# A graph network block on one core: another order of the opening on all engines, and own products by halves of the weights

**Profiler page.** One profiled execution on the slowest core, in us unless ns is written; L12 is line 12 of the kernel. 1 busy time (PEld: TensorE's weight loads), 2 busy tenths in 40 slices (PEclk: granted clock), 3 DMA queues, 4 the chain that ended last, 5 costly groups with the idle time before them and its releaser, 6 DMA issues.

```text
span 386.2 us, 6925 instructions
## 1 busy us (share of the span) xinstructions
PE 362.5 (94%) x2272; PEld 325.4 (84%) x2272; DVE 297.2 (77%) x784; ACT 258.2 (67%) x577; POOL 170.8 (44%) x190
## 2 busy tenths in 40 slices
PE   4758999999999999999999999999999999999993
PEld 4647989898998989898998989898998979888972
DVE  5697898689695978689695978689695978466655
ACT  3678985868497676868496676868497766562242
POOL 2774777437251825337251825337251724141000
PEclk9788999999999999999999999999999999999998
DMA  8512002020030303020020303020020000000001
GB/s 282 190 67 84 0 3 84 0 90 21 13 99 0 110 0 112 1 81 29 16 93 0 109 0 109 0 81 28 28 83 2 27 3 30 0 28 2 27 2 54
DMA packets 9963, 19.16 MB, mean 50 GB/s; under 512 B 1104, under 2 KB 1616, under 8 KB 9808
## 3 DMA queue, kind: packets, MB, share of 16 engines
q1 hardware_dynamic: 9648, 18.36, 13.9%
q10 hardware_dynamic: 288, 0.47, 0.4%
HBM read 14.62 MB, written 4.19 MB: 49 GB/s over the span
## 4 chain that ended last, share of the span: by engine, by line
PE 71%; DVE 16%; ACT 5%; issue 3%; DMA 2%; POOL 2%; SPq 0%; DVEq 0%; POOLq 0%; ACTq 0%
PE psum L430 16%; PE psum L330 9%; PE psum L331 8%; PE psum L332 8%; PE psum L343 7%; PE psum L465 6%; PE psum L402 5%; PE psum L377 3%; PE psum L353 3%; DVE stats L875 2%; DVE RES L907 2%; DVE stretch_b L1017 2%; PE psum L365 2%; PE psum L359 1%; ACT xn L716 1%
## 5 line engine op out<-in xcount | busy, mean ns | idle before, releaser
L1278 POOL TENSOR_TENSOR c_lo<-c,c_hi 128x512 fp32r<-128x512 f32 x16 | 26.3, 1641 | 96.7 <-DVE k_node L947 96.2
L1006 DVE TENSOR_TENSOR nmp_lo<-psum,nmp_hi 128x512 fp32r<-128x512 f32 x16 | 11.0, 690 | 37.3 <-ACT nmp_hi L724 37.3
L1234 POOL TENSOR_TENSOR roots<-powers,minus_half 128x8 f32<-128x8 f32 x16 | 29.6, 1849 | 22.8 <-ACT adjT L643 20.9
L343 PE MATMUL psum<-adjT,h 128*128 128x256 f32 x128 | 34.0, 412 | 4.8 <-ACT h L649 4.8
L700 ACT ACTIVATE kL<-psum 32x256 fp32r<-32x256 f32 x32 | 12.0, 374 | 37.0 <-PE psum L445 36.6
L1286 POOL TENSOR_TENSOR sums_lo<-sums,sums_hi 128x650 fp32r<-128x650 f32 x16 | 24.6, 1540 | 24.2 <-ACT sums_hi L674 24.2
L343 PEld LDWEIGHTS psum<-adjT,h 128*128 128x128 f32 x128 | 25.3, 208 | 8.2 <-ACT adjT L643 5.0
L465 PE MATMUL psum<-kern,msg 128*128 128x256 f32 x128 | 30.3, 379 | 0.4 <-DVE kern L997 0.4
L649 ACT ACTIVATE h<-X,shift,scale 128x128 f32<-128x128 f32 x64 | 26.6, 482 | 5.2 <-POOL shift L1240 5.0
L430 PE MATMUL psum<-sums_hi,w_hi 128*128 128x256 f32 x168 | 29.9, 295 | 0.1
L330 PE MATMUL psum<-hT_hi,w_hi 128*128 128x512 f32 x64 | 29.2, 455 | 0.9 <-DVE hT_lo L914 0.9
(11 more groups left out here) (160 smaller groups left out, 1071.7 us busy)
## 6 DMA issues: line engine op xcount, KB each, us to landing
ADJ<-in_adj SPq DMA_DIRECT2D x32, 256.0 KB, 3.2
X<-in_x SPq DMA_DIRECT2D x15, 256.0 KB, 3.5
out_y<-stretch_a SPq DMA_DIRECT2D x15, 256.0 KB, 2.1
stretch_a<-in_taps SPq DMA_DIRECT2D x1, 1088.0 KB, 7.9
gates_f<-in_gates SPq DMA_DIRECT2D x1, 576.0 KB, 5.2
X<-in_x ACTq DMA_DIRECT2D x1, 256.0 KB, 2.7
out_y<-stretch_a SPq DMA_DIRECT2D x2, 128.0 KB, 1.7
small<-in_small ACTq DMA_DIRECT2D x1, 200.5 KB, 4.4
```

The source lines that it names most:

```text
L343: last = pe.matmul(out[:, b * N:(b + 1) * N], h0[:, b * NT + mt, :], adjT[d][:, b, mt, :], start=mt == 0, stop=mt == NT - 1)
L1234: pool.tensor_tensor(roots0[q][:], powers0[:], minus_half[:], ALU.pow).then_inc(roots0_ready, 1)
L1278: pool.tensor_tensor(c1_lo[:, :, 2 * q:2 * q + 2, 2:2 + QPH], c1[q][:, :, C1PAD:C1PAD + N].rearrange("p b (j f) -> p f b j", f=4), c1_hi[: ...
```

**Old kernel.**

| what | value |
|---|---|
| time, median of 3 runs (lowest to highest) | 387.79 us (386.98 to 388.64) |
| the profiled execution: its own time, its span | 387.99 us, 386.2 us |
| busy share of the span: PE, DVE, ACT, POOL | 94%, 77%, 67%, 44% |
| chain of waits, by engine | PE 71%, DVE 16%, ACT 5%, issue 3%, DMA 2%, POOL 2% |
| chain of waits, lines named by the page | own products L402 5%, residual L907 2%, VectorE's add to the own sums L1017 2% |
| PE busy, 70 to 100 us | 29.70 of 30.00 us |

**Computes.**

```python
# x: (32, 256, 128) f32, adj: (32, 256, 256) f32, d = 128
def graph_layer(h, adj, W, b):
    deg = adj.sum(axis=1) ** -0.5
    return einsum('bnm,bmo->bno', deg[:, :, None] * adj * deg[:, None, :], h @ W) + b

def gated_layer(x):
    xc = transpose(x, (0, 2, 1))
    c = relu(bn1(conv1d(xc, conv1_w)))                 # one tap
    c = bn2(conv1d(c, conv2_w, pad=8))                 # 17 taps
    x_conv = transpose(relu(c + xc), (0, 2, 1))
    s = x @ w_se.T + b_se                              # 3 features
    A = exp(-(squared distances of the rows of s))
    x_nmp = einsum('bnm,bmd->bnd', A * adj, relu(x @ w_msg.T + b_msg))
    gi = concat([x_conv, x_nmp], -1) @ w_ih.T + b_ih   # a GRU cell: gates r, z, n
    gh = x @ w_hh.T + b_hh
    ...
    return (1 - z) * n + z * x

x = x + graph_layer(relu(layernorm(x)), adj, L0_weight, L0_bias)
x = x + gated_layer(relu(layernorm(x)))
```

**Patch.** The order of the items of the opening changes on TensorE, ScalarE, VectorE and GpSimd. The idle products ahead of the first aggregation grow from 12 calls to 28 (each call is two recorded matmuls), and further ones are put before and after the first transposes. The own products, in the opening and in every odd step of the sweep, take first the half `z = 0` of the weights for both banks and then `z = 1`. No computed item is added or dropped; the sweep is otherwise the same. The diff, cut to its core (weight copies and subtractions that only move are mostly left out):

```diff
@@ -384,8 +384,8 @@
 
                 k = 0
                 for part in range(3):
-                    for p in range(2):
-                        for z in range(2):
+                    for z in range(2):
+                        for p in range(2):
                             for t in range(A0):
                                 if a <= k < b:
                                     if k == 0:
@@ -473,43 +473,50 @@
 
 
             pe.wait_ge(ident_ready, 1)
-            keep_busy(12)
-            aggregate(0, 0)
+            keep_busy(28)
+            aggregate(0, 0, graphs=(0,))
+            keep_busy(3)
+            aggregate(0, 0, graphs=(1,))
             pe.wait_ge(small_loaded, 16)
             project(0, ps_out, uT_early)
             keep_busy(3)
-            aggregate(1, 1, ps_u1, graphs=(0,))
-            keep_busy(3)
-            aggregate(1, 1, ps_u1, graphs=(1,))
+            aggregate(1, 1, ps_u1)
             project(1, ps_out1, uT_early)
+            keep_busy(12)
             transpose_h(0)
+            keep_busy(6)
             pe.wait_ge(front_loaded, 16)
             message_inputs(0, 0)
             pe.wait_ge(x1_ready, 1)
-            aggregate(2, 2)
+            aggregate(2, 2, graphs=(0,))
             pe.wait_ge(w1_lo_ready, 1)
             pe.wait_ge(consts_ready, 16)
             first_conv(0, 0)
+            keep_busy(6, ps_nmp)
+            aggregate(2, 2, graphs=(1,))
             pe.wait_ge(hT_lo_ready, 1)
             transpose_h(1)
-            project(2)
-            keep_busy(6, ps_nmp)
-            pe.wait_ge(hT_lo_ready, 2)
-            transpose_k(0)
+            keep_busy(12, ps_nmp)
             pe.wait_ge(c1_hi_ready, 1)
             pe.wait_ge(c1_ready, 1)
             first_conv(1, 1)
-            keep_busy(6, ps_nmp)
+            keep_busy(3, ps_nmp)
+            pe.wait_ge(hT_lo_ready, 2)
+            transpose_k(0)
+            keep_busy(3, ps_nmp)
+            project(2)
+            keep_busy(3, ps_nmp)
             pe.wait_ge(msg_b_ready, 1)
             distances(0)
-            keep_busy(6, ps_nmp)
-            own_conv(1, 0, 20)
+            own_conv(1, 0, 10)
+            pe.wait_ge(kern_ready, 2)
+            message_inputs(1, 1)
+            own_conv(1, 10, 20)
+            messages(0)
+            own_conv(1, 20, 30)
             pe.wait_ge(kR_ready, 2)
             transpose_h(2)
-            messages(0)
-            pe.wait_ge(kern_ready, 2)
-            message_inputs(1, 1)
-            own_conv(1, 20, 40)
+            own_conv(1, 30, 40)
             pe.wait_ge(hT_lo_ready, 3)
             transpose_k(1)
             own_conv(1, 40, 60)
@@ -731,70 +738,65 @@
 
             copy_adj(0, 0)
             copy_adj(1, 1, graphs=(0,))
-            relu_h0(0, 0, graphs=(0,))
+            relu_h0(0, 0)
             copy_adj(1, 1, graphs=(1,))
-            relu_h0(0, 0, graphs=(1,))
             copy_u(0, ps_u, uT_early)
-            copy_adj(2, 2, graphs=(0,))
             act.wait_ge(u_done, 1)
             relu_h0(1, 1)
-            copy_adj(2, 2, graphs=(1,))
+            act.wait_ge(front_loaded, 16)
+            act.activation(w_hi[:, W1:WHH], w1_f, ACT.Copy).then_inc(plain_hi, 1)
+            copy_adj(2, 2, graphs=(0,))
             act.wait_ge(out_done, 1)
             copy_u(1, ps_u1, uT_early)
-            act.wait_ge(front_loaded, 16)
-            act.activation(w_hi[:, W1:WHH], w1_f, ACT.Copy).then_inc(plain_hi, 1)
+            copy_adj(2, 2, graphs=(1,))
+            act.wait_ge(taps_loaded, 16)
+            act.activation(w_hi[:, SUM_T:WEND].rearrange("p (k o) -> p k o", k=AT), taps[:, 4:1 + 4 * AT:4, :],
+                           ACT.Copy).then_inc(rest_hi, 1)
             norm_x1(0, 0)
-            copy_adj(3, 3, graphs=(0,))
             relu_h(0, 0)
             act.wait_ge(u_done, 2)
-            relu_h0(2, 0, graphs=(0,))
+            relu_h0(2, 0)
+            act.wait_ge(hT_done, 1)
+            norm_x1(1, 1)
+            act.wait_ge(vectors_ready, 4)
+            act.wait_ge(consts_ready, 16)
+            c1_parts(0, 0, False)
+            c1_parts(0, 0, True)
+            relu_h(1, 1)
+            copy_adj(3, 3, graphs=(0,))
+            split_own(0)
+            act.wait_ge(hT_done, 2)
+            copy_u(2)
+            c1_parts(1, 1, False)
+            copy_k(0)
+            relu_msg(0)
+            act.wait_ge(out_done, 2)
+            exp_kernel(0)
+            split_own(1)
+            split_sums(0, 0)
+            copy_adj(3, 3, graphs=(1,))
+            act.wait_ge(hT_done, 2)
+            act.wait_ge(out_done, 3)
+            norm_x1(2, 2)
+            c1_parts(1, 1, True)
+            relu_h(2, 2)
+            act.wait_ge(gates_loaded, 16)
+            act.activation(w_hi[:, WHH:W2], gates_f[:], ACT.Copy).then_inc(gates_hi, 1)
+            act.wait_ge(kernel_done, 2)
+            copy_k(1)
             act.wait_ge(sum_z_ready, 2)
             act.activation(w_hi[:, SUM:SUM_T].rearrange("p (k o) -> p k o", k=S0 + S1), sum_z[:],
                            ACT.Copy).then_inc(rest_hi, 1)
...
+            relu_msg(1)
             act.wait_ge(own_f_ready, 2)
...
-            relu_msg(1)
-            act.wait_ge(kernel_done, 2)
-            copy_k(1)
-            act.wait_ge(u_done, 3)
-            relu_h0(3, 1, graphs=(0,))
+            split_nmp(0, 0)
             act.wait_ge(nmp_done, 1)
             exp_kernel(1)
-            relu_h0(3, 1, graphs=(1,))
             split_sums(1, 1)
-            act.wait_ge(gates_loaded, 16)
-            act.activation(w_hi[:, WHH:W2], gates_f[:], ACT.Copy).then_inc(gates_hi, 1)
+            act.wait_ge(u_done, 3)
+            relu_h0(3, 1)
             act.wait_ge(c1_lo_ready, 1)
...
+            dve.tensor_tensor(own_f[:, 0, 1:HALF + 1, :], taps[:, 1:TAPS + 1:2, :], taps[:, 0:0 + TAPS:2, :],
+                              ALU.subtract).then_inc(own_f_ready, 1)
             measure_x(2, 0)
             residual0(0, 0, 0)
             measure_rows(0, 0)
             combine_rows(0)
             combine_x(2)
+            residual0(1, 1, 1, ps_out1, msg)
+            measure_rows(1, 1)
             dve.wait_ge(plain_hi, 1)
             dve.tensor_tensor(w_lo[:, W1:WHH], w1_f, w_hi[:, W1:WHH].bitcast(F32),
                               ALU.subtract).then_inc(w1_lo_ready, 1)
-            residual0(1, 1, 1, ps_out1, msg)
-            measure_rows(1, 1)
-            dve.wait_ge(taps_loaded, 16)
-            dve.wait_ge(taps_padded, 4)
-            dve.tensor_tensor(own_f[:, 0, 1:HALF + 1, :], taps[:, 1:TAPS + 1:2, :], taps[:, 0:0 + TAPS:2, :],
-                              ALU.subtract).then_inc(own_f_ready, 1)
...
             split_h(0, 0)
+            dve.wait_ge(small_loaded, 16)
+            distance_operands(0)
             dve.wait_ge(own_f_ready, 2)
...
-            distance_operands(0)
+            dve.wait_ge(taps_loaded, 16)
+            dve.wait_ge(taps_padded, 4)
...
             dve.wait_ge(own_f_ready, 2)
             dve.tensor_tensor(own_z[:, 0], own_f[:, :, 1:1 + 2 * A0:2, :], own_f[:, :, 0:0 + 2 * A0 - 1:2, :],
                               ALU.subtract).then_inc(own_z_ready[0], 1)
-            combine_x(3)
-            residual0(2, 0, 2)
-            split_h(1, 1)
             dve.wait_ge(msg_done, 1)
             message_bias(0)
+            split_h(1, 1)
+            measure_x(3, 1)
+            dve.wait_ge(own_hi, 1)
+            dve.tensor_tensor(w_lo[:, OWN:OWN + (A0 + A1) * P].rearrange("p (f k o) -> p f k o", f=2, k=A0), own_z[:, 0],
+                              w_hi[:, OWN:OWN + (A0 + A1) * P].bitcast(F32).rearrange("p (f k o) -> p f k o", f=2, k=A0),
+                              ALU.subtract).then_inc(own_lo, 1)
+            residual0(2, 0, 2)
             measure_rows(2, 2)
             dve.wait_ge(shift1_ready, 2)
             combine_rows(2)
+            mask(0, 0)
+            dve.wait_ge(kT_done, 1)
+            distance_operands(1)
+            dve.wait_ge(own_hi, 2)
...
+            combine_x(3)
+            split_h(2, 2)
             dve.wait_ge(rest_hi, 1)
...
+            dve.wait_ge(msg_done, 2)
+            dve.wait_ge(nmp_done, 1)
+            message_bias(1)
+            dve.wait_ge(gates_hi, 1)
+            dve.tensor_tensor(w_lo[:, WHH:W2], gates_f[:], w_hi[:, WHH:W2].bitcast(F32),
+                              ALU.subtract).then_inc(gates_lo, 1)
+            dve.wait_ge(vectors_ready, 4)
+            add_h(1, 1, 0)
+            add_h(1, 1, 1)
+            split_nmp(0, 0)
+            mask(1, 1)
+            dve.wait_ge(rest_hi, 2)
             dve.wait_ge(sum_z_ready, 2)
...
-            mask(0, 0)
-            dve.wait_ge(own_hi, 1)
...
@@ -1317,21 +1319,21 @@
             root_x(2, 0, rows_used=4)
             pool.wait_ge(xn1_ready, 1)
             root_x1(1)
+            pool.wait_ge(c1_hi_ready, 1)
+            split_c1(0, 0)
             pool.wait_ge(x1_ready, 1)
             bias_x(2, 0)
             pool.wait_ge(c1_ready, 1)
```

(29 more changed lines are left out.)

**Effect.** The kernel needs nearly the same time, 0.41% more.

The kernel takes 389.39 us after the change (median of 6 runs, 388.77 to 390.11) against 387.79 us before (386.12 to 388.64): a ratio of 1.0041 with a 95% interval of 1.0021 to 1.0060, so it is slower by 0.4%, where 384.7 us was forecast. The profiled execution took 388.90 us, with a span of 387.1 us (before 387.99 and 386.2).

A forecast was written before the change was run, and what follows sets the result against it. TensorE, busy almost without a gap from about 37 us, was taken as the bound, so an earlier start counts fully. Gains of 0.8, 1 and 2.3 us made 4.1, less 1 for waits: net 3.1, giving 384.7 us, range 382.4 to 387.4.

The forecast's parts named there:

- the early chain moves by 0.8 us: Opening: two adjacency-block copies move behind pair 0's row scaling, so pair 2's reload, awaited by VectorE, comes 0.8 us sooner.
- more idle products ahead win 1 us on the first message inputs: Opening, TensorE: clock was 0.56 at 25 to 30 us, message inputs 2.09 us against 1.06 later; gain some 1 us.
- the split of pair 1 and the own products move up by some 2.3 us: Opening: pair 1's split goes ahead of pair 2's residual, and 1.34 us of idle products before the own convolution go; 2.3 us.
- 1 us is to be taken off for new waits: Opening: ScalarE's copies and exponentials nearer their users, VectorE's weight differences in one stretch before the split; 1 us deducted.
- The forecast's condition: From about 37 us: the opening's gain carries over one for one if VectorE and ScalarE feed the sweep as early.
- the strongest way to a slower time: Sweep's seven odd steps: first own sums complete five products later, losing 4.2 us if VectorE's add sets them; slower overall 0.11.

**Why the prediction was wrong.**

The main cause of the slower time is the order of work at the seam between the opening and the sweep. The sweep's first shared products of the 17-tap convolution wait for the low part of pair 1's messages, which VectorE makes once ScalarE has made the high part; in all ten profiled executions they start 0.21 us behind its end. After the change VectorE came to it at 59.36 us in place of 58.67, and the shared products started 0.69 us later, although the convolution's own products ahead of them had started 3.11 us earlier. Two chains end there together. VectorE's own was the later one: two subtractions of weights kept it until 59.44 us and took 2.62 and 2.29 us, because they fell together with GpSimd's low part of the sums and its biased inputs; apart from these they took 1.34 and 1.21 us. The other is ScalarE's, done at 58.96 us: two weight copies ahead of the exponentials of pair 1 let TensorE wait 2.26 us, and behind that wait it is granted half its clock, so the messages end late. The orders undone one by one and together (roots are GpSimd's, and ScalarE scales rows by them; with each time its ratio to the kernel before, run beside it on the same chip):

| time, us (ratio) | roots and scaled rows of pair 3 late | early |
|---|---|---|
| exponentials behind the copies | 389.39 (1.0041, the change) | 388.64 (1.0018) |
| exponentials first | 390.44 (1.0078) | 387.49 (0.9990) |

Both together give the whole loss back, 1.9 us from 389.39, to the time of before (interval of the ratio 0.9980 to 1.0000). The roots early together with idle products that keep the clock up in the wait do the same, 387.78 us (0.9993); those idle products alone do nothing, 389.87 us (1.0047), since VectorE comes to the low part of the messages at 59.37 us all the same. What the early roots cured in VectorE's chain is, by the rows, that ScalarE scaled pair 3 ahead of its high part of the sums, so that GpSimd's low part of the sums came behind VectorE's subtractions.

- That the early chain moves by 0.8 us, since the reload of pair 2's input is asked for sooner: right in its direction. It was asked for at 12.08 us in place of 13.25 and landed at 15.86 in place of 17.49 in the two profiled executions; with the same opening it landed between 15.1 and 17.3 us in the other profiled runs, so how much is gained is in part chance.
- That more idle products ahead win 1 us on the first message inputs: right, 1.13 us in place of 2.09, at a granted clock of 1.00 in place of 0.56 from 25 to 30 us.
- That the split of pair 1 and the own products move up by some 2.3 us besides: too much by far. Of the 3.11 us by which the own products start earlier, 2.48 were there at the split of pair 0 (24.66 us in place of 27.14), so this term brought some 0.6 us. VectorE no longer idles 1.98 us for pair 2's residual ahead of the split of pair 1, but two differences of weights (0.82 and 0.69 us) moved to there, and one that stood there before took 2.85 us in place of 1.48, beside GpSimd. And the idle products just ahead of the own ones did not all go: from the first convolution of pair 1 on, 18 recorded ones were left of 24.
- That 1 us is to be taken off for new waits: this is the step that failed. Of the 3.11 us at the own products, 2.23 were left at the first convolution of pair 2, and at the shared products TensorE was 0.69 us late: 3.8 us went, where 1 us was taken off. The forecast's condition, that the gain carries over only if VectorE and ScalarE feed the sweep as early, is what did not hold; it was not priced from the order of their lists, though the diff shows the copies ahead of the exponentials, the subtractions behind the mask, and GpSimd's roots behind the pair sums.
- That the strongest way to a slower time is the order by halves of the weights, which would cost up to 4.2 us and give about 389 us: wrong, and that the measured time lies near that figure is luck. With the old order put back in the sweep alone the kernel took 389.22 us against 389.39, and the stretch from the shared products to the end was shorter by 0.2 us.

Why one chain's cure could make it worse: VectorE and GpSimd hold each other up here, and an earlier VectorE only changes who waits. In the kernel after, GpSimd began its low part of the sums at 54.46 us, VectorE's subtraction came at 54.62 and ended 1.2 us after GpSimd was done; of its 2.62 us, 1.4 lie beside GpSimd's work and 1.2 behind it. With the exponentials first, VectorE was in front, and GpSimd's scale of 128x4 elements, 0.20 us in the kernels before and after, ended 3.51 us after it began, when VectorE's last subtraction ended. For that scale ScalarE's rows of pair 3 waited, and behind them in its list stands the high part of the messages, done only at 60.05 us: so the shared products came later still. The Trainium skill, "SBUF — State Buffer", section "Who interferes with whom", says of such a pair that "Issue order, not op shape, decides who blocks"; the first of these cases agrees, with 2.62 against 1.34 us. The second, 3.51 against 0.20 us, agrees only in part: VectorE's mask was begun ahead of the scale (52.48 and 52.71 us), but the two subtractions at 53.68 and 54.95 were not, and the scale still ended behind them.

What stays open: the kernel with both chains mended is as fast as before, not faster. Its shared products start 35.84 us behind the first transposes where 35.30 us were measured before; its messages still wait 1.20 us for the mask, and its shared products 0.81 us. The trace names GpSimd's low part of the sums for the latter, which ended at 59.13 us; the low part of the messages ended at 59.42, 0.21 us ahead of them as elsewhere, and its high part was made only at 58.70, with ScalarE at work without a gap up to then. That these waits are what keeps the opening's lead from the end is read from its trace, not tried. Nor were the two parts of the early roots tried apart, GpSimd's order and ScalarE's.

**What to carry to other kernels.**

When a change starts a stretch earlier, follow each engine's own list up to the next point where they all meet, and price the latest of them there: the lead is worth only what the slowest chain lets through. Where two chains end within some tenths of a microsecond, curing one can show nothing or make it worse, so cure them in pairs and time all four combinations. When a trace leaves open which of several conditions came last, hold it against the other kernels' traces: here one distance, 0.21 us, was the same in all ten. A short wait of TensorE can be filled with idle products of the same length, which paid here only where nothing else ended as late.

**What the runs showed of the hardware.**

- A single wait of 2.26 us of TensorE, with the array busy on either side, was followed by a granted clock of 0.50 (54 to 56 us), and the messages of pair 1 took 2.62 us in place of 1.97; in the kernel with the roots put back a wait of 2.27 us was followed by 0.50 from 56 to 58 us, and they took 3.54 us. In the kernel with the exponentials first, waits of 1.31, 1.75 and 1.40 us with products between them left the clock at 1.00 from 50 to 60 us.
- A GpSimd operation on 128x4 elements took 3.51 us in place of 0.20 beside VectorE's operations with two inputs in SBUF, and VectorE's subtraction of 128x1152 elements 2.62 us in place of 1.34 beside GpSimd's. The Trainium skill, "GPSIMD Engine Reference", section "Key points", names the shared interfaces; the size is this case's.
